# Reordering the work of four engines in a gated recurrence followed by a feed-forward layer

### Which function is being tuned?

```python
_layernorm(x) = (x - mean(x)) / sqrt(var(x) + 1e-5)      # over the features
# layer 1: x = x + _layernorm(attn(_layernorm(x)))
x_conv = causal_depthwise_conv(x, conv_weight, conv_bias)     # 4 taps
r_t = sigmoid(x_conv @ Wr_w.T + Wr_b)
i_t = sigmoid(x_conv @ Wi_w.T + Wi_b)
a_t = power(sigmoid(log_a), 8.0 * r_t)
b_t = sqrt(clip(1.0 - a_t * a_t, 1e-06, None)) * (i_t * x_conv)
h = parallel_scan(a_t, b_t)              # h[t] = a[t] * h[t-1] + b[t], with clips
attn = rmsnorm(h @ out_w.T, norm_w)
# layer 2: x = x + _layernorm(ffn(_layernorm(x)))
xr = mu_r * x + (1.0 - mu_r) * x_prev    # x_prev: x shifted by one token
xk = mu_k * x + (1.0 - mu_k) * x_prev
r = sigmoid(xr @ W_r)
k_act = square(relu(xk @ W_k))
ffn = r * (k_act @ W_v)
```

### What does the change do?

No operation is added or left out. Their order in the programs of ScalarE, VectorE, GpSimd and SyncE is changed, and with it some waits:

- In a recurrent chunk `mul_t` of the first half goes right behind the fourth `scan_r`, that of the second half behind the seventh. ScalarE evicts the convolution's second half ahead of the second half of `exp_s`; in chunk 0 the first half's exponentials go between the sigmoids of gate i.
- In the last recurrent chunk `norm3(0)` goes ahead of `mul_u` and `scan_h` of the chunk before, `shift_diff(0)` ahead of `scan_r`, and `mix_k(0)` ahead of the last `steps`. The square root there is written to `dq`, as in the other chunks, and no longer to `ub`; relu of chunk 0 waits for its last reader.
- In the feed-forward part `add_x2` is spread between the evictions of v, `add_y` of the first two quarters moves behind them to the next chunk's head, all `mul_q` go ahead of `square_k`, and ScalarE's squares are spread likewise. SyncE's stores of y and its loads of x follow that order.
- GpSimd computes chunk 0's first norm between the loads of `wr` and `wi`, and issues the load of `ow` once the first four transposing DMAs are done.

The core of the diff (the hunks of SyncE's feed-forward loop, of `ln1_rstd`'s and `ln4_rstd`'s order, and of ScalarE's later feed-forward chunks are left out):

```diff
@@ -230,7 +230,7 @@
                     store_o(c - 1)
-            on.wait_ge("u", 2 * NCH)
+            on.wait_ge("sqrt", 2 * NCH)
             for s in range(SUB):
...
@@ -348,18 +346,24 @@
             weight("wr", "w_wr0", 0, 512)
+            on.wait_ge("g_set", 2)
+            ln1_rstd(0, 0)
             weight("wr", "w_wr1", 512, D)
+            ln1_rstd(0, 1)
             weight("wi", "w_wi0", 0, 512)
             weight("wi", "w_wi1", 512, D)
-            weight("ow", "w_ow")
-            on.wait_ge("g_set", 2)
-            ln1_rstd(0)
-            ln1_rstd(1)
             for c in range(NCH):
+                if c == 0:
+                    ln1_rstd(1, 0)
+                    ln1_rstd(1, 1)
                 if c + 1 < NCH:
                     halo(c + 1)
+                if c == 0:
+                    on.wait_ge("tr13", 16)
+                    weight("ow", "w_ow")
                 if c + 2 < NCH:
-                    ln1_rstd(c + 2)
+                    ln1_rstd(c + 2, 0)
+                    ln1_rstd(c + 2, 1)
                 if c == LAST - 1:
...
@@ -574,11 +579,10 @@
                 on.wait_ge("mn", 2 * c + hf + 1)
+                on.wait_ge("eg", 8 * (c + 1))
                 fs = slice(4 * hf, 4 * hf + 4)
-                if c < LAST:
-                    on.wait_ge("eg", 8 * (c + 1))
-                a.activation(dq[:, fs, :] if c < LAST else ub[:, fs, 1:CH + 1], ub[:, fs, 1:CH + 1],
-                             AF.Sqrt, bias=1.0, scale=-1.0).then_inc(S["sqrt"], 1)
+                a.activation(dq[:, fs, :], ub[:, fs, 1:CH + 1], AF.Sqrt, bias=1.0, scale=-1.0
+                             ).then_inc(S["sqrt"], 1)
 
...
@@ -615,7 +619,7 @@
                 else:
-                    on.wait_ge("eg", 8 * NCH)
+                    on.wait_ge("u", 2 * NCH)
                 a.activation(ka[:, 2 * h:2 * h + 2, :], pair(2 * h), AF.Relu, bias=0.0, scale=1.0
...
@@ -675,38 +679,59 @@
                     sig_i(c, m)
-                if c < LAST:
+                    if m == 3 and c == 0:
+                        for n in range(4):
+                            exp_s(0, n)
+                        for n in range(4):
+                            exp_g(0, n)
+                if c == 0:
                     for m in range(KC):
+                        evict_xc(1, m)
+                    for m in range(4, KC):
+                        exp_s(0, m)
+                    for m in range(4, KC):
+                        exp_g(0, m)
+                elif c < LAST:
+                    for m in range(4):
                         evict_xc(c + 1, m)
-                        if c >= 1:
-                            exp_s(c, m)
-                    if c == 0:
+                        exp_s(c, m)
+                    for m in range(4, KC):
+                        evict_xc(c + 1, m)
+                    for m in range(4, KC):
+                        exp_s(c, m)
+                    for s in range(SUB):
+                        if c == LAST - 1:
+                            evict_o(c - 1, s)
+                            square_x2(0, s)
+                        else:
+                            exp_g(c, 2 * s)
+                            exp_g(c, 2 * s + 1)
+                            evict_o(c - 1, s)
+                    if c == LAST - 1:
                         for m in range(KC):
-                            exp_s(0, m)
-                    for s in range(SUB):
-                        if c == LAST - 1:
-                            square_x2(0, s)
-                        exp_g(c, 2 * s)
-                        exp_g(c, 2 * s + 1)
-                        if c >= 1:
-                            evict_o(c - 1, s)
+                            exp_g(c, m)
                 else:
-                    for m in range(KC):
+                    square_o(1, 0)
+                    square_o(1, 1)
+                    evict_o(c - 1, 0)
+                    square_o(1, 2)
+                    square_o(1, 3)
+                    for m in range(4):
                         exp_s(c, m)
-                    evict_o(c - 1, 0)
+                    evict_o(c - 1, 1)
+                    for m in range(4):
+                        exp_g(c, m)
+                    evict_o(c - 1, 2)
+                    evict_o(c - 1, 3)
+                    for m in range(4, KC):
+                        exp_s(c, m)
+                    for m in range(4, KC):
+                        exp_g(c, m)
                     for hf in range(2):
                         sqrt(c, hf)
-                    evict_o(c - 1, 1)
-                    for m in range(KC):
-                        exp_g(c, m)
-                        if m == 3:
-                            evict_o(c - 1, 2)
-                    evict_o(c - 1, 3)
 
...
                 if c == 0:
-                    for s in range(SUB):
-                        square_o(1, s)
                     relu(0, 0)
...
@@ -715,14 +740,26 @@
                         square_q(1, s)
-                    for s in range(SUB):
-                        square_x2(1, s)
-                    for s in range(SUB):
-                        evict_o(LAST, s)
-                        square_o(2, s)
-                    for s in range(SUB):
-                        square_q(2, s)
-                        sig_f(0, s)
+                    evict_o(LAST, 0)
+                    evict_o(LAST, 1)
+                    evict_o(LAST, 2)
+                    square_x2(1, 0)
+                    square_x2(1, 1)
+                    evict_o(LAST, 3)
+                    square_x2(1, 2)
+                    square_x2(1, 3)
+                    square_o(2, 0)
+                    sig_f(0, 0)
+                    square_o(2, 1)
+                    sig_f(0, 1)
+                    square_o(2, 2)
+                    square_o(2, 3)
+                    sig_f(0, 2)
+                    square_q(2, 0)
+                    square_q(2, 1)
+                    sig_f(0, 3)
+                    square_q(2, 2)
+                    square_q(2, 3)
                 else:
...
@@ -821,8 +862,7 @@
                 v.tensor_tensor(tb[:, fs, :], tb[:, fs, :],
-                                dq[:, fs, :] if c < LAST else ub[:, fs, 1:CH + 1], ALU.mult
-                                ).then_inc(S["u"], 1)
+                                dq[:, fs, :], ALU.mult).then_inc(S["u"], 1)
 
...
@@ -969,24 +1009,28 @@
                 if c >= 1:
+                    if c == LAST:
+                        for s in range(SUB):
+                            norm3(0, s)
                     for hf in range(2):
...
                     if c == LAST:
-                        for s in range(SUB):
-                            norm3(0, s)
+                        shift_diff(0)
                 for m in range(KC):
...
                         carry_r(c, 0)
+                        mul_t(c, 0)
                     if m == 6:
-                        mul_t(c, 0)
+                        mul_t(c, 1)
+                if c == LAST:
+                    mix_k(0)
                 steps(c, 1)
                 carry_r(c, 1)
-                mul_t(c, 1)
                 if c + 2 < NCH:
...
@@ -1000,10 +1044,7 @@
                         ln1_norm(c + 2, s)
-                elif c == LAST:
-                    shift_diff(0)
                 min_s(c, 1)
-            mix_k(0)
             for hf in range(2):
...
@@ -1023,44 +1064,43 @@
                         mul_q(2, s)
-                    for s in range(SUB):
-                        add_x2(2, s)
-                    shift_diff(1)
-                    mix_k(1)
-                    evict_v(0, 0)
-                    evict_v(0, 1)
-                    mix_r(1)
-                    halo_f(1)
-                    for j in range(2, 8):
-                        evict_v(0, j)
                 else:
+                    add_y(c - 1, 0)
+                    add_y(c - 1, 1)
                     if c < LAST:
...
                     if c + 2 < NCH:
-                        mul_q(c + 2, 0)
-                        mul_q(c + 2, 1)
+                        for s in range(SUB):
+                            mul_q(c + 2, s)
                     square_k(c, 0)
-                    if c + 2 < NCH:
-                        mul_q(c + 2, 2)
-                        mul_q(c + 2, 3)
                     add_y(c - 1, 2)
...
                     add_y(c - 1, 3)
-                    if c < LAST:
-                        shift_diff(c + 1)
-                        mix_k(c + 1)
-                        mix_r(c + 1)
-                        halo_f(c + 1)
-                    if c + 2 < NCH:
-                        for s in range(SUB):
-                            add_x2(c + 2, s)
-                    for j in range(8):
-                        evict_v(c, j)
-                add_y(c, 0)
-                add_y(c, 1)
-            add_y(LAST, 2)
-            add_y(LAST, 3)
+                if c < LAST:
+                    shift_diff(c + 1)
+                    mix_k(c + 1)
```

(79 more changed lines are left out.)

### What did one profiled run look like?

The page is one execution under the profiler, slowest core; times in us unless marked ns, Lnnn a source line. Parts: engine busy times, 40 slices in busy tenths (PEclk is TensorE's granted clock), DMA queues, the critical chain, the costliest instruction groups (busy, mean ns, idle before and its releaser), DMA issues.

```text
span 853.4 us, 11934 instructions; the slowest of 8 cores (846.4 to 853.4 us)
## 1 busy us (share of the span) xinstructions
PE 745.9 (87%) x3456; PEld 337.4 (40%) x3456; DVE 631.6 (74%) x920; ACT 565.4 (66%) x792; POOL 205.5 (24%) x429
## 2 busy tenths in 40 slices
PE   4887789989899998989855887998989899999994
PEld 4532334434344443434322333343434344444441
DVE  4673796997969999693979837886868787876624
ACT  5535769587894978769747673757475665845434
POOL 3000001010010101200100204727454554634404
PEclk7998999999999999999987989999999999999998
DMA  7995605319080170804892892546365574705112
GB/s 156 214 175 124 148 1 197 51 29 307 10 233 15 13 235 0 247 0 138 163 186 64 250 285 99 149 131 203 112 199 146 179 168 147 199 1 148 50 51 98
DMA packets 94704, 113.53 MB, mean 133 GB/s; under 512 B 65840, under 2 KB 69936, under 8 KB 94640
## 3 DMA queue, kind: packets, MB, share of 16 engines
q1 hardware_dynamic: 86304, 100.20, 40.9%
q0 software_dynamic: 8336, 12.58, 9.7%
HBM read 76.06 MB, written 33.55 MB: 128 GB/s over the span
## 4 chain that ended last, share of the span: by engine, by line
PE 25%; DVE 22%; issue 19%; ACT 11%; POOL 11%; DMA 6%; SPq 5%; DVEq 1%; POOLq 0%; ACTq 0%
PE PS L414 16%; DVE gb L832 8%; PE PS L396 4%; POOL tmp L267 4%; ACT junk L535 4%; PE PS L500 3%; POOL rs L267 3%; SPq L181 2%; DMA ln1F<-ln 2%; SPq L191 2%; DMA xin<-x 2%; POOL tmp L278 2%; DVE r L786 2%; DVE dq L800 2%; DVE ln L875 2%
## 5 line engine op out<-in xcount | busy, mean ns | idle before, releaser
L500 PE MATMUL PS<-xc,w_a 128*128 128x512 bf16 x512 | 114.9, 386 | 34.5 <-DVE xc L884 19.2
L414 PE MATMUL PS<-w_c,hb 128*128 128x512 bf16 x512 | 112.7, 379 | 18.7 <-ACT xc L558 16.0
L396 PE MATMUL PS<-xc,w_b 128*128 128x512 bf16 x512 | 113.7, 383 | 8.0 <-ACT r L543 5.7
L396 PE MATMUL PS<-xc,w_a 128*128 128x512 bf16 x512 | 111.8, 379 | 2.1 <-ACT xc L558 2.1
L500 PEld LDWEIGHTS PS<-xc,w_a 128*128 128x128 bf16 x512 | 50.3, 99 | 98.9 <-issue 42.1
L792 DVE TENSOR_TENSOR_SCAN ub<-r,ub,lcol 128x512 f32<-128x512 bf16 x64 | 82.2, 1284 | 7.2 <-DVE r L786 1.2
L414 PEld LDWEIGHTS PS<-w_c,hb 128*128 128x128 bf16 x512 | 49.1, 98 | 82.4 <-issue 25.2
L278 POOL TENSOR_SCALAR tmp<-mv 128x2 f32<-128x2 f32 x16 | 7.2, 451 | 302.4 <-DVE mv L770 302.3
L396 PEld LDWEIGHTS PS<-xc,w_b 128*128 128x128 bf16 x512 | 50.3, 99 | 70.5 <-issue 11.9
L832 DVE TENSOR_TENSOR_SCAN gb<-gb,hcar,tb 128x512 f32<-128x512 f32 x64 | 76.0, 1258 | 0.0
L396 PEld LDWEIGHTS PS<-xc,w_a 128*128 128x128 bf16 x512 | 50.0, 98 | 62.7 <-issue 2.8
(11 more groups left out here) (116 smaller groups left out, 1225.1 us busy)
## 6 DMA issues: line engine op xcount, KB each, us to landing
xin<-x SPq DMA_DIRECT2D x44, 512.0 KB, 6.2
y<-ob SPq DMA_DIRECT2D x8, 2048.0 KB, 8.9
qt<-y SPq DMA_DIRECT2D x32, 512.0 KB, 5.3
y<-ob SPq DMA_DIRECT2D x32, 512.0 KB, 2.9
ub<-x SPq DMA_DIRECT2D x12, 512.0 KB, 4.7
gb<-x SPq DMA_DIRECT2D x8, 512.0 KB, 6.8
w_a<-wr POOLq DMA_DIRECT2D x2, 1024.0 KB, 20.0
w_b<-wi POOLq DMA_DIRECT2D x2, 1024.0 KB, 39.0
```

What stands on the lines that cost most here:

```text
L396: mm = pe.matmul(bank(m), wsb[name][:, k, m * 128:(m + 1) * 128], xc[:, k, :], start=(k == 0), stop=(k == KC - 1))
L414: mm = pe.matmul(bank(j), act[:, k, s * 128:(s + 1) * 128], rhs(k)[:, half * 512:(half + 1) * 512], start=(k == 0), stop=(k == KC - 1))
L500: mm = pe.matmul(bank(m), wsb["fk"][:, k, m * 128:(m + 1) * 128], xk[:, k, :], start=(k == 0), stop=(k == KC - 1))
```

### What were the times without the change?

| what | us |
|---|---|
| time, median of 3 runs | 857.11 |
| lowest, highest run | 855.88, 941.81 |
| the profiled execution's time | 854.95 |
| its span (slowest core) | 853.4 |
| spans of the 8 cores | 846.4 to 853.4 |
| TensorE busy in the span | 745.9 (87%) |
| VectorE busy | 631.6 (74%) |
| ScalarE busy | 565.4 (66%) |
| GpSimd busy | 205.5 (24%) |
| recurrent chunk, 225 to 276 us of the span: TensorE busy | 48.69 of 51 |
| feed-forward chunk, 604 to 649 us: TensorE busy | 41.47 of 45 |
| change of layers, 379 to 530 us: TensorE busy | 116.59 of 151 |
| start, 0 to 62 us: TensorE busy | 45.06 of 62 |

### Faster or slower?

Run time went down by 3.9%.

The changed kernel took 823.03 us (median; 822.08 to 824.74) where the kernel before took 856.57: a ratio of 0.9613, 95% interval 0.9591 to 0.9636, faster by 3.9%. The profiled execution's spans are 811.6 to 823.2 us on the 8 cores (846.4 to 853.4 before).

What follows compares the result with a forecast made beforehand. TensorE was taken as the limit in most stretches, so the gain is its removed waits unless another engine's loop takes over: 13, 13, 9 and 6 us, sum 41 of 857, forecast 816 us, range 797 to 838.

Steps and rivals of the forecast that it cites:

- Main cause: Recurrent chunks: output product waits for the conv result's eviction, which waits for gate i's product; 16.0 us in 12 waits.
- Recurrent chunks: Gate i's product three to four scans ahead, ScalarE and VectorE's loop also limiting: 2.6 us less per chunk, 13 us.
- Start: Before the recurrent chunks: the 6.1 us wait for the first transposes mostly goes when ow's load leaves; 6 us.
- Change of layers: Between the layers: earlier third norm brings h's scan only about 5 us sooner, evictions save about 8 more; 13 us together.
- evictions by need: Between the layers, behind the product that waits for h's scan: save about 8 us more.
- the early norm's worth: Between the layers: third norm ahead of h's scan and weight loads; transposes end earlier, h's scan comes about 5 us sooner.
- Feed-forward chunks: With v's eviction ahead of the adds, which take 4.8 us, 9 of the remaining 16 us of waits go.
- The way to the other side: ScalarE's reordered queue delays sigmoids and relus; 14 steady chunks return their gain, leaving some 15 us: 842 us; 0.09 within 2%, 0.03 slower.

### Why was the prediction right, and which of its terms were not?

The forecast was 816 us within 797 to 838, the kernel took 823. The side, the size and the main cause were right, but the closeness is partly luck: errors cancel. On the slowest cores the start and the recurrent chunks gave 28.9 us where 19 were forecast, the change of layers gave 7.1 us for 13, and the feed-forward chunks lost 5.7 us where they should have given 9.

**Main cause.** The kernel got faster above all because the output product no longer waits for the eviction of the convolution: these waits fell from 16.0 to 0.5 us. Gate i's product, which frees xc for that eviction, moved ahead between the scans, and ScalarE's order moved with it: the six recurrent chunks went from 314.3 to 296.1 us on every core, 18.2 of the 30.2 us between the slowest cores' spans. Put back alone, the product costs 13.4 us of that stretch, and the time rises from 823.0 to 837.8 us; moved alone in the kernel before, it gives 8.6 us there and a time of 848.7 for 855.2 us. Where the chunks repeat, both parts are needed: over chunks 3 to 6 a chunk took 51.1 us before, 51.1 with the product put back but ScalarE's new order kept, 50.2 with the product's move alone, and 48.7 to 49.0 with both.

**Recurrent chunks: right cause, right size where they repeat; the first was left out.** 13 us were forecast, as 2.6 us less per chunk, which is the worth of five. The five chunks behind chunk 1 went from 256.0 us to 243.3 to 244.5, 2.3 to 2.6 us less each. The 2.6 was a little more than the 2.4 us by which the forecast's 51.1 us per chunk exceeds its 48.7 us of products, but a chunk without a wait took 48.4 us. What the forecast has no term for is chunk 1: it went from 58.25 to 51.59 us on the slowest cores. Before, TensorE waited there 4.33 us for gate r's sigmoids, and the 64 products behind that wait took 15.66 us for 13.97; after, it waited 2.57 us. With the product's move alone in the kernel before the 4.33 us stayed, with the product alone put back in the changed kernel they were gone. So ScalarE's new order in chunk 0 or the earlier start took them off; the runs do not tell which.

**Start: right cause, right size.** 6 us were forecast for ow's load, since it ran beside the first transposes. With that load alone put back, the four transposes took 25.55 us for 16.68, TensorE waited 6.4 us for them again, and the time rose by 6.6 us. The start itself got 10.65 us shorter on the slowest cores, and all of that hangs on the load: put back, the start took 74.7 to 80.2 us, about what it took before the change (75.6 to 80.7), although chunk 0's earlier norm still let the first gate product start some 3 us sooner. About 3 us of the gain are lost again in chunk 1, since the recurrent chunks take 292.9 to 294.4 us behind the late start and 296.1 behind the early one.

**Change of layers: size right at full clock, half the reason wrong.** 13 us were forecast, 5 of them from an earlier scan of h behind the early norm, 8 from evictions by need. The slowest cores show 7.1 us, but the changed kernel's slowest is one of two cores whose granted clock was 0.81 late in this stage and behind it. On the other six, at full clock (0.965 to 0.970 in the mean), the stage took 120.6 to 124.3 us, for 131.4 to 137.6 on the eight cores before. The early norm did what was said of it on the slowest cores: the transposes took 5.4 us of issue for 27.7 and the first feed-forward product came earlier, its wait 5.8 for 19.2 us. But with the norm put back the stage stayed at 120.3 to 124.0 us. The step that failed is the early norm's worth: on a core at full clock h's output product did start 1.8 us sooner than with the norm put back, but behind a new wait of 9.79 us; it ran at a granted clock of 0.83, between the levels of 1.2 and 2.4 GHz, in 16.70 us for 13.98, and lost there what it had won. So the gain is the evictions' as far as the runs tell. For v's it is shown: with the old feed-forward order put back, which has v's evictions behind the adds, the stage took 125.7 to 128.9 us, some 4.5 us more on average. For layer 1's last evictions it is only argued: before, core 2's TensorE waited there 6.4 us for them and 4.6 us for v's, after for neither.

**Feed-forward chunks: wrong.** 9 us were forecast from v's eviction ahead of the adds; the six chunks got 5.7 us longer on the slowest cores, 275.9 for 270.2 (275.2 to 276.8 at full clock). The step that failed counted the waits that go, and took no account of what the new order puts ahead of relu. The waits for v's eviction did shrink (15.3 us on the slowest core before, at most 4.7 on any core after), but those for relu rose from 7.4 to 18.8 us on a core at full clock. There the fourth relu starts 24.9 to 30.1 us into the first five of the six chunks, for 23.6 to 26.5 before: it stands behind a norm that now waits 2.60 us for GpSimd's statistics (at most 0.78 before), and behind two squares of 1.04 us that were put ahead of it. The long waits cost twice: behind one of 3.21 us the granted clock was 0.69, and 16 products took 5.20 us for 3.61. On that core TensorE's idle time over the six chunks rose by only 1.5 us, and its busy time by 4.3 us for the same products. With this relu alone ahead of that norm, the six chunks took 261.4 us at full clock, 8.8 us less than before the change: nearly the whole forecast gain was there, and one operation in a queue gave it away. With the whole old feed-forward order back they took 269.0 to 269.2 us, but the time only fell to 820.1 us, since the change of layers lost most of what they won.

**The way to the other side.** It was said that ScalarE's reordered queue might hold back sigmoids and relus so that each chunk returns its gain, for 842 us (with the 13 and 6 us that the forecast itself gives to the change of layers and the start it would be 838). It did so in the feed-forward chunks and not in the recurrent ones.

### What carries over to other kernels?

Where one stage is full of waits for the same eviction, look for the operation that frees its input and move that between others; check the engine that does the eviction as well: in a settled chunk one of the two moves alone gave 1.0 us, the other nothing, and both 2.1 to 2.4. When a queue is reordered, list for each operation that TensorE waits for what now stands ahead of it and what that in turn waits for: a relu behind one norm and two squares cost 14 us here, part of it through the lower clock behind each long wait. Count the first chunk of a loop by itself: here it gave 6.7 us that no term had, and five settled chunks 11.6. A wait taken off one of two chains that meet shows up on the other; put it back alone to see what it is worth.

### What did the runs show of the hardware that was not expected?

In the changed kernel's profiled execution the granted clock of two neighbouring cores stayed low for some 170 us behind the change of layers, in full work; the other six had 0.95 to 0.97 over that time. Cores 1 and 2, the stretch from 460 to 527 us (its length, busy time and instructions of PE, PEld, DVE, ACT and POOL, granted clock, DMA share, GB/s):

```profile
460.00:527.00 67.00, 67.00 (x256) 27.74 (x255) 48.05 (x83) 44.77 (x69) 32.74 (x59) 0.81 0.70 197
...
460.00:527.00 67.00, 60.10 (x273) 26.83 (x277) 54.41 (x93) 42.76 (x65) 32.81 (x56) 1.00 0.58 175
```

On core 1 TensorE works without a pause at 0.81, which is neither of the levels of 1.2 and 2.4 GHz, about 0.262 us per product of 512 columns (67.00 by 256); core 2 is at 2.4 GHz, with pauses for relu. Ahead of it, core 1's TensorE had waited 5.77 and 10.38 us, but core 2's 5.6 and 9.79, so these waits don't tell the two apart. The Trainium skill, in "TensorE: Matmul & The Clock Gate", section Part 1: The HAM clock gate, names a peak-current limiter at 13/16 of 2.4 GHz as a third level, which takes a whole die. The trace agrees with the level (0.81 for 0.8125), but cores 2 and 3 of the same die had 0.95 or more over that stretch; in another execution of the changed kernel all four cores of that die had a mean clock of 0.937 to 0.941. In the 14 executions of the kernel before that ran beside the experiments no core had a mean clock below 0.957; of the changed kernel's four, two had cores at 0.937 to 0.942 (two cores and four). Where relu was moved ahead, two such cores made 817 us of 806. What sets it off was not tried.
